# A two-stage graph transformer on one core: values after the first scores, idle products at the start, and new orders of a period in both graph stages

## What was changed

The bias fold of the value weights moves to another bank, next to that of the key weights in time. Groups of idle products of the identity with itself (11, 9 and 3, each 128x128) are put on TensorE before and between the first folds and projections; nothing reads their result. Group 0's scores now come ahead of both halves of its values. VectorE normalises group 1 ahead of the first masks, and leaves the split of `wo`, the output bias and the first residual to period 0; the fold of the MLP's shift goes to period 0 too, in two halves. In both graph stages the lists of steps of a period are set in another order on TensorE, ScalarE, VectorE and GpSimd, mostly with the boundary between two periods moved and single steps swapped. No computed product is added or left out but for the idle ones. The core of the diff (the lists of ScalarE, and those of the hop stage on the other engines, are changed likewise):

```diff
                 cv_wide = raw_weight(KH, 128)
-                fold_bank = {"wq": pv_bank, "wk": score_bank[2], "wv": score_bank[2]}
+                fold_bank = {"wq": pv_bank, "wk": score_bank[2], "wv": wo_bank}
                 bo_bank = pv_bank
-                fold_at = {"wq": 0, "wk": 0, "wv": KH}
+                fold_at = {"wq": 0, "wk": 0, "wv": MC}
                 cols_loaded = sem("cols_loaded")
                 rows_loaded = sem("rows_loaded")
...
 
                     for t in PERIODS:
                         if 0 <= t - 1 < GROUPS:
+                            normalise_round(t - 1, 1)
+                        if 0 <= t - 1 < GROUPS:
+                            normalise_round(t - 1, 2)
+                        if 0 <= t - 1 < GROUPS:
+                            normalise_round(t - 1, 3)
+                        if 2 <= t + 1 < GROUPS:
+                            root(t + 1)
+                        if t + 1 == GROUPS:
+                            mlp_root(pool, 0)
+                        if 1 <= t + 1 < GROUPS:
+                            mask(t + 1, 0)
+                        if 1 <= t + 1 < GROUPS:
...
-                    def fold_mlp_shift():
+                    def fold_mlp_shift(part):
 
                         pe.wait_ge(mlp_loaded[0], 16)
-                        for m in range(MC):
+                        for m in range(part * MC // 2, (part + 1) * MC // 2):
                             for k in range(KH):
                                 b = COLS["ln2_b"].start + k
                                 last = nc.tensor.matmul(wo_bank[:, m:m + 1], w1_raw[:, k, m * 128:(m + 1) * 128],
...
+                    def keep_busy(n):
+
+                        for _ in range(n):
+                            nc.tensor.matmul(score_bank[0][:, 0:N], ident[:, :], ident[:, :], start=True, stop=True)
+
+                    pe.wait_ge(consts_ready, 2)
+                    keep_busy(11)
                     fold_norm_shift(("wq",))
-                    pe.wait_ge(consts_ready, 2)
-                    for chunk in range(7):
+                    keep_busy(9)
+                    for chunk in range(6):
                         if chunk == 2:
-                            fold_norm_shift(("wk",))
-                        if chunk == 4:
-                            fold_norm_shift(("wv",))
-                        if chunk == 6:
-                            fold_value_shift()
-                        if chunk in (2, 4, 6):
+                            fold_norm_shift(("wk", "wv"))
+                            keep_busy(3)
+                        if chunk in (2, 4):
                             pe.wait_ge(w_split, KH * (chunk // 2))
                         project(0, chunk, first=True)
+                    fold_value_shift()
+                    scores(0, 0)
+                    pe.wait_ge(w_split, KH * 3)
+                    project(0, 6)
+                    project(0, 7)
 
                     for t in PERIODS:
+                        if 1 <= t < GROUPS:
+                            project(t, 7)
+                        if 0 <= t - 1 < GROUPS:
+                            weigh(t - 1, 3)
                         if t == GROUPS + 1:
                             pe.wait_ge(pt_copied, GROUPS * SLOTS - 1)
...
                             weigh(t - 1, 5)
                         if 0 <= t - 1 < GROUPS:
                             output(t - 1, 0)
+                        if t == 0:
+                            fold_mlp_shift(0)
                         if 0 <= t < GROUPS:
                             scores(t, 1)
+                        if t == 0:
+                            fold_mlp_shift(1)
                         if 0 <= t - 1 < GROUPS:
                             weigh(t - 1, 6)
                         if 1 <= t + 1 < GROUPS:
@@ -617,21 +634,15 @@
                         if 1 <= t + 1 < GROUPS:
                             project(t + 1, 5)
                         if 0 <= t < GROUPS:
+                            transpose_probs(t, 3)
+                        if 0 <= t < GROUPS:
                             weigh(t, 1)
-                        if 0 <= t < GROUPS:
...
                             project(t + 1, 6)
-                        if 0 <= t + 1 < GROUPS:
+                        if 1 <= t + 1 < GROUPS:
                             scores(t + 1, 0)
-                        if t == -1:
-                            fold_mlp_shift()
                         if 0 <= t < GROUPS:
                             weigh(t, 2)
-                        if 0 <= t < GROUPS:
-                            weigh(t, 3)
-                        if 0 <= t + 1 < GROUPS:
-                            project(t + 1, 7)
 
                 @block.scalar
                 def _(act):
...
+                    def fold_output_bias():
+                        dve.wait_ge(bo_product_ready, 1)
+                        dve.wait_ge(rows_loaded, 16)
+                        nc.vector.tensor_tensor(bo_folded[:, :], bo_bank[:, 0:F], row("bo"), ALU.add)\
+                            .then_inc(bo_ready, 1)
+                        dve.wait_ge(bo_ready, 1)
+
                     norm_stats(0)
                     dve.wait_ge(cols_loaded, 16)
                     split_weight_parts("wq")
                     normalise(0)
                     split_weight_parts("wk")
+                    split_low(dve, 0, hi_ready, lo_ready)
                     fold_q_bias()
-                    split_low(dve, 0, hi_ready, lo_ready)
+                    fold_other_biases()
                     split_weight_parts("wv")
-                    fold_other_biases()
-                    split_weight_parts("wo")
                     norm_stats(1)
-                    dve.wait_ge(bo_product_ready, 1)
-                    dve.wait_ge(rows_loaded, 16)
-                    nc.vector.tensor_tensor(bo_folded[:, :], bo_bank[:, 0:F], row("bo"), ALU.add)\
-                        .then_inc(bo_ready, 1)
-                    dve.wait_ge(bo_ready, 1)
-                    residual(0)
-                    values(0, 0)
+                    normalise(1)
 
                     for t in PERIODS:
-                        if 0 <= t - 1 < GROUPS:
-                            invert_sums(t - 1, 7)
-                        if 0 <= t < GROUPS:
-                            mask_round(t, 1)
+                        if 0 <= t < GROUPS:
+                            mask_round(t, 2)
                         if 0 <= t - 1 < GROUPS:
                             take_attention(t - 1, 1)
                         if 0 <= t < GROUPS:
...
-                            mask_round(t, 2)
-                        if 0 <= t < GROUPS:
                             mask_round(t, 3)
+                        if t == 0:
+                            fold_output_bias()
+                            residual(0)
                         if 0 <= t < GROUPS:
                             invert_sums(t, 0)
                         if 0 <= t - 2 < GROUPS:
                             add_output(t - 2, 1)
-                        if 0 <= t < GROUPS:
-                            invert_sums(t, 1)
                         if 1 <= t + 1 < GROUPS:
                             split_low_half(dve, t + 1, 0, hi_ready, lo_ready)
                         if t + 1 == GROUPS:
                             split_low_half(dve, 0, 0, m_hi_ready, m_lo_ready)
+                        if 0 <= t < GROUPS:
+                            invert_sums(t, 1)
+                        if 0 <= t - 1 < GROUPS:
+                            take_attention(t - 1, 2)
                         if 1 <= t + 1 < GROUPS:
                             split_low_half(dve, t + 1, 1, hi_ready, lo_ready)
                         if t + 1 == GROUPS:
                             split_low_half(dve, 0, 1, m_hi_ready, m_lo_ready)
                         if t == 0:
-                            dve.wait_ge(fold_ready, 1)
+                            split_weight_parts("wo")
+                            norm_stats(2)
...
@@ -1187,7 +1206,7 @@
                     return g * 8 + (8 if par else 16)
 
 
-                PERIODS = range(-2, GROUPS + 2)
+                PERIODS = range(-2, GROUPS + 3)
 
 
                 @block.sync
...
 
                     for t in PERIODS:
                         if 0 <= t - 1 < GROUPS:
-                            back(t - 1, 0, 1)
-                        if 0 <= t - 1 < GROUPS:
-                            transpose_probs(t - 1, 5)
+                            back(t - 1, 0, 0)
+                        if 1 <= t + 1 < GROUPS:
+                            project(t + 1, 0)
+                        if 0 <= t - 2 < GROUPS:
+                            back(t - 2, 1, 2)
+                        if 1 <= t + 1 < GROUPS:
+                            project(t + 1, 1)
+                        if 0 <= t - 1 < GROUPS:
...
-                        if 0 <= t + 1 < GROUPS:
-                            project(t + 1, 2)
```

(162 more changed lines are left out.)

125 lines of the change are left out of this document (13 added, 112 removed).

## What the kernel has to compute

```python
# layer 0, of each graph
nx = _ln(x, ln1_g, ln1_b)
q, k, v = heads(nx @ wq + bq), heads(nx @ wk + bk), heads(nx @ wv + bv)
bias = jnp.where(adj_matrix > 0, 0.1 * edge_attr_matrix * adjf, -jnp.inf)[:, None]   # edge_attr is adj here
attn = jax.nn.softmax(einsum(q, k) / np.sqrt(HD) + bias, axis=-1)
x1 = x + (attn_times_v @ wo + bo)
x = x1 + jax.nn.gelu(_ln(x1, ln2_g, ln2_b) @ w1 + b1, approximate=False) @ w2 + b2
# layer 1
q, k, v = x @ Wq.T + bq, x @ Wk.T + bk, x @ Wv.T + bv
pros = jax.nn.softmax(jnp.where(adj == 0, MASK_VAL, einsum(q, k)), axis=-1)
z = v
for _ in range(4):
    z = 0.9 * einsum(pros, z) + 0.1 * v
y = x + z
return (y - mean) / jnp.sqrt(var + LN_EPS) * gamma + beta
```

## Baseline

| | before |
|---|---|
| median of 3 runs | 1241.59 us (1241.16 to 1241.62) |
| the profiled execution, its time / its span | 1241.87 us / 1239.9 us |
| PE (TensorE matmul) busy | 1187.5 us, 96% of the span, 13372 matmuls |
| DVE (VectorE) busy | 1004.0 us, 81% |
| ACT (ScalarE) busy | 812.7 us, 66% |
| POOL (GpSimd) busy | 632.0 us, 51% |
| PE's share of the chain that ended last | 84% |

### One profiled run, no edit

How to read it: one execution, slowest core, us unless ns; L and a number is a source line. 1 busy time by engine, 2 the same in 40 slices (tenths; PEclk the granted TensorE clock), 3 DMA queues, 4 the chain that set the end, 5 groups by cost and what they waited for, 6 DMA issues and landing times.

```text
span 1239.9 us, 36883 instructions
## 1 busy us (share of the span) xinstructions
PE 1187.5 (96%) x13372; PEld 1027.4 (83%) x13372; DVE 1004.0 (81%) x3874; ACT 812.7 (66%) x2787; POOL 632.0 (51%) x551
## 2 busy tenths in 40 slices
PE   6899999999998999999999999799999999999985
PEld 6677877777786899999999999688888888888874
DVE  6888888888885776776677675579999999999996
ACT  1788888898987222222222222688998888888883
POOL 5777778777763121121121121266666666666663
PEclk9899999999999999999999999999999999999999
DMA  5001011010000100000000000000010001001001
GB/s 200 27 27 53 27 30 51 27 53 27 28 2 2 43 0 0 0 0 0 0 0 0 0 0 10 9 11 28 28 37 28 28 34 39 28 27 37 20 20 44
DMA packets 15179, 31.78 MB, mean 26 GB/s; under 512 B 1584, under 2 KB 4400, under 8 KB 15024
## 3 DMA queue, kind: packets, MB, share of 16 engines
q1 hardware_dynamic: 12336, 25.96, 6.1%
q10 hardware_dynamic: 2688, 3.81, 0.9%
HBM read 21.38 MB, written 8.39 MB: 24 GB/s over the span
## 4 chain that ended last, share of the span: by engine, by line
PE 84%; DVE 8%; DMA 4%; issue 2%; ACT 2%; POOL 0%; DVEq 0%; POOLq 0%; SPq 0%; ACTq 0%
PE bank L1043 15%; PE bank L182 14%; PE bank L221 11%; PE bank L1340 10%; PE bank L230 6%; PE bank L1350 5%; PE bank L243 5%; PE bank L1331 4%; DMA xin<-x_in 4%; PE bank L518 4%; PE bank L479 3%; PE bank L492 3%; PE bank L214 2%; DVE stats L746 1%; PE bank L174 1%
## 5 line engine op out<-in xcount | busy, mean ns | idle before, releaser
L1073 ACT ACTIVATE hid<-bank,b_folded 128x512 f32<-128x512 f32 x128 | 88.3, 691 | 252.6 <-PE bank L182 252.6
L673 ACT ACTIVATE probs<-probs,least 128x128 f32<-128x128 f32 x512 | 198.5, 394 | 45.9 <-DVE least L775 45.8
L1252 POOL TENSOR_TENSOR h_probs<-h_probs,shares 128x512 f32<-128x512 f32 x128 | 133.3, 1042 | 177.0 <-DVE shares L1594 175.6
L1469 ACT ACTIVATE h_probs<-h_probs,h_least 128x128 f32<-128x128 f32 x512 | 198.7, 399 | 5.1 <-DVE h_least L1582 5.1
L393 POOL TENSOR_TENSOR probs<-probs,a_shares 128x512 f32<-128x512 f32 x128 | 132.4, 1045 | 55.7 <-DVE a_shares L802 55.5
L1043 PE MATMUL bank<-w_hi,hid_hi 128*128 128x256 f32 x512 | 146.5, 286 | 1.8 <-DVE hid_lo L1095 1.8
L1043 PE MATMUL bank<-w_hi,hid_lo 128*128 128x256 f32 x512 | 145.5, 284 | 0.0
L1043 PE MATMUL bank<-w_lo,hid_hi 128*128 128x256 f32 x512 | 145.4, 284 | 0.0
L1093 DVE CAST hid_hi<-hid 128x512 fp32r<-128x512 f32 x128 | 84.9, 663 | 73.9 <-ACT hid L1073 73.9
L1340 PE MATMUL bank<-h_probsT,z 128*32 128x128 f32 x4096 | 130.2, 276 | 4.0 <-DVE z L1608 3.0
L156 POOL TENSOR_SCALAR var_eps<-moments 128x4 f32<-128x4 f32 x16 | 3.7, 229 | 241.0 <-DVE moments L151 240.9
(11 more groups left out here) (139 smaller groups left out, 3533.1 us busy)
## 6 DMA issues: line engine op xcount, KB each, us to landing
xin<-x_in SPq DMA_DIRECT2D x16, 512.0 KB, 3.6
out<-y SPq DMA_DIRECT2D x32, 256.0 KB, 2.0
adj_sb<-adj_in SPq DMA_DIRECT2D x16, 256.0 KB, 3.8
h_adj_sb<-adj_in SPq DMA_DIRECT2D x16, 256.0 KB, 2.8
acts<-w ACTq DMA_DIRECT2D x2, 1024.0 KB, 11.4
rows<-vec_rows ACTq DMA_DIRECT2D x1, 640.0 KB, 6.6
acts<-wq ACTq DMA_DIRECT2D x1, 256.0 KB, 4.7
acts<-wk ACTq DMA_DIRECT2D x1, 256.0 KB, 5.0
```

What stands on the lines that cost most here:

```text
L673: last = nc.scalar.activation(probs[pair][:, j, h, :], probs[pair][:, j, h, :], ACT.Exp, scale=-1.0, bias=least[pair][:, j, h:h + 1], accu ...
L1073: nc.scalar.activation(hid[m % RING][:, :], bank[m % RING][:, :], ACT.Gelu, bias=b1_folded[:, m:m + 1]).then_inc(gelu_done, 1)
L1252: nc.gpsimd.tensor_tensor(part, part, shares[slot % 2][:, :, :].unsqueeze(3) .broadcast_to([128, PAIR, KH, N]), ALU.mult).then_inc(normali ...
L1469: last = nc.scalar.activation(probs[pair][:, j, h, :], probs[pair][:, j, h, :], ACT.Exp, scale=-1.0, bias=least[pair][:, j * H + h:j * H + ...
```

## Timing with the edit

Run time stayed within half a per cent, up by 0.19%.

The changed kernel takes 1241.78 us (1240.21 to 1246.26, 22 runs); the kernel before, timed beside it, 1240.43 us (1236.21 to 1243.41, 22 runs). The ratio is 1.0019, 95% interval 1.0010 to 1.0028: 2.4 us slower by the ratio, where 6.6 us faster were forecast (1235.0 for 1241.6 us).

A forecast was written before the change was run, and what follows sets the result against it. TensorE was taken to bound the kernel, so order pays only where it idles or runs at the low clock. 1241.6 - 4.0 (start) - 2.6 (attention) = 1235.0 us; no range was given, only 1244 us as the strongest slower outcome.

The forecast's parts named there:

- The start: From the kernel's start to the first scores: idle products, reordering and moved VectorE work together save 4.0 us.
- The query products: At the start, idle products run ahead bring the fast clock to the twelve query products, saving 2.2 us.
- The scores ahead of the values: At the start, putting the fold and half of the values behind the first scores saves about 1.2 us.
- The 0.4 us put down for three idle products: At the start, the three idle products directly ahead of the queries cost about 0.4 us.
- The attention waits: In attention, the new order gives back a third of the weighing's 7.8 us wait in 10 places, 2.6 us.
- The rival: A new 0.3 us wait in each of about 30 periods, VectorE having little slack: 1244 us; no chance given.
- The hop stage: No idle time to win in its steady part; seam and tail put at zero.

## Afterwards

### Why the prediction was wrong

**The main cause.** The kernel was forecast at 1235.0 us, 6.6 us faster; it took 1241.78 us for 1240.43. It is 0.19% slower because its new order of a period in attention (the fixed list of steps that each engine runs for one group of graphs) loses more than the new start wins: in the profiles the start leads by 6.5 us at period 2, and periods 2 to 10 last 23.69 us each for 22.40, 10.3 us in all. The largest single loss is one step of VectorE's list: the split of an MLP weight part into two halves of its precision, moved from ahead of mask round 6 to right ahead of the next group's normalisation. That pushes the normalisation into two products that GpSimd runs then, and its four instructions take 3.49 us instead of 1.97; the split's own second instruction takes 0.84 us instead of 0.43. VectorE's attention result comes late, and TensorE waits 1.40 us for it in each of these periods instead of 0.45. With that step alone put back the changed kernel took 1229.35 us for 1241.78. With that step alone moved in the kernel before, it took 1248.38 us for 1240.42. And with VectorE's list left as changed but GpSimd's products held back until the normalisation was done, it took 1228.52 us.

The Trainium skill, SBUF — State Buffer, section "Who interferes with whom", says that VectorE and GpSimd share one pair of SBUF ports, that a `tensor_scalar` in a two-port mode takes from it, as does an instruction with two SBUF inputs beside a GpSimd instruction that reads SBUF, and that the later of the two blocks until the other's instruction has ended. Beside GpSimd's two products the traces agree: a normalising instruction of 256 columns takes 0.40 us with GpSimd idle, 1.12 us beside the first product (1.07 us) and 1.38 us beside the second (1.34 us), and each ended 0.15 us after the product did (210.02 us after 209.86, 211.32 after 211.17). Beside GpSimd's one-input conversion they don't show a full block: the split's second instruction ran from 207.39 to 208.23 us, inside a conversion that ran from 207.34 to 208.83 us, and in the kernel before one normalising instruction took its 0.40 us, from 208.72 us on, inside one that ran from 208.04 to 209.59 us. GpSimd's spans in a profile are rough, and no trace names the mode in which an instruction ran. The runs show the slowing by concurrency; that the port is its mechanism stands in the Trainium skill alone.

**The start: forecast 4.0 us, right in size, in part by luck.** The first scores began 4.4 us earlier (21.96 for 26.36 us), and by the second scores of period 1 the lead was 5.5 us. The terms came out otherwise. The query products took 3.57 us from first to last start, not 4.83: 1.3 us of the 2.2 us forecast for them, since the fast pace came in their midst. The scores ahead of the values gave 1.4 us where 1.2 were forecast. The 0.4 us put down for three idle products wasn't lost: the queries began 0.2 us earlier. And 1.4 us came from a term that the forecast didn't have: the fold (products of one column that turn the layer norm's shift into a bias) no longer stands between the queries and the keys, so that the gap between their starts fell from 1.66 to 0.23 us. All this is one execution: other profiles with the same start have the first scores at 20.30 to 23.54 us. Without the idle products the changed kernel took 1246.67 us, so they are worth 3 us by the ratios and 4.9 us by the medians, more than was put on the queries; in the profiles the folds before them speed up too (1.88 us for 3.41).

**The attention waits: forecast 2.6 us back out of 7.8, wrong.** This is the step that failed. The forecast took the earlier place of graph 2's attention on VectorE, and the later one of the fourth weighing (a weighing multiplies probabilities with values), for a gain of a third of the wait. But the wait of each period stands ahead of the third weighing, which needs graph 0's attention taken, and in VectorE's list that comes behind the moved split and the normalisation. TensorE's wait for it went from 7.8 to 14.5 us. The forecast left the move of the split out, and did not ask what runs on GpSimd beside each moved VectorE step. With the split put back alone the wait fell to 1.1 us: without that collision the new order gives back more than the third that was forecast.

**TensorE's own list: not costed, and worth a second loss.** Two adjacent weighings were taken apart. A pair together takes 0.58 us to the next product's start, two apart 0.35 us each, and the second one apart costs another 0.1 us ahead of it and 0.1 us behind it: 0.32 us a period. Putting them together again took the kernel with the split put back from 1229.35 to 1223.15 us, and the changed kernel, with nothing else put back, from 1241.78 to 1237.88 us.

**What the new order gained unseen.** With the split back and the weighings together the period is 21.9 us, shorter than the 22.40 before, and the kernel 18 us faster than before. The 0.5 us is TensorE's own wait of 0.45 us in each of these periods before, which is gone. The likely reason is VectorE's wait for the next input, here from 62 to 400 us before, which the changed kernel's trace doesn't have:

```profile
DVE stats L746 <- DMA xin<-x_in: 11.9, 12, 2.7
```

The load is triggered by the residual sum, among others, and that now stands one mask round earlier. That this makes up the 0.5 us was not tried by itself.

**The rival: right in kind, wrong in place.** The forecast's strongest way to a slower kernel, 1244 us, was a small new wait in each period: 0.3 us in about 30 periods, read from the hop stage, where VectorE is busiest. It came in attention, 0.95 us more of wait in eight periods, with VectorE busy 91% of the time (87% before). The hop stage, with all its lists reordered, stayed within 1 us (455.0 and 454.2 us from the MLP's end to TensorE's last start), as forecast.

### What to carry to other kernels

A duration read from a trace holds for the neighbours it had there. When a step is moved on VectorE, look up what GpSimd runs at its new time, and where the list is tight keep VectorE's instructions on SBUF data away from GpSimd's long two-input products; a wait that keeps them apart can be worth more than it costs (13 us here). To forecast what a new order does to a wait, find the instruction that ends it and every step ahead of it in its engine's list, the moved ones too. When a period is set by a loop through two engines, find the loop: here 0.32 us less work on the engine that was seen waiting still made the period 0.32 us shorter.

### What the runs showed of the hardware

- The meeting is one-sided here: GpSimd's first product took 1.07 us in the step shown in both kernels (1.04 in the median of all) and the second 1.34 for 1.29 us, beside VectorE instructions that went from 0.40 to 1.12 and 1.38 us.
- VectorE's 256-column `tensor_scalar` took 0.40 us alone and 0.40 to 0.83 us beside GpSimd's one-input conversion. In the median from 80 to 275 us it took 0.55 us before, where it met mostly the conversion, and 0.97 us in the changed kernel, where two of each period's four met the products.
- With the same instructions at the start, the pace of TensorE went from 0.43 to 0.23 us for 512 columns at times that differ between profiles: amid the query products in the changed kernel, ahead of all of them with the split put back, a step that runs only later. The first scores moved from 21.96 to 20.30 us with it.
